# Switch experts over 48 gap-free chunks, each with its own expert's weights

**Trace summary.** How to read it: one execution, slowest core, us unless ns; L and a number is a source line. 1 busy time by engine, 2 the same in 40 slices (tenths; PEclk the granted TensorE clock), 3 DMA queues, 4 the chain that set the end, 5 groups by cost and what they waited for, 6 DMA issues and landing times. The chain is left out here.

```text
span 4458.1 us, 70637 instructions
## 1 busy us (share of the span) xinstructions
PE 3675.2 (82%) x23540; PEld 2797.3 (63%) x23540; DVE 3363.8 (75%) x6250; ACT 2559.3 (57%) x5049; POOL 1780.8 (40%) x2209
## 2 busy tenths in 40 slices
PE   0069999999399999999997778888799975559999
PEld 0049999998399999999996521111122224459999
DVE  7948888888477777777776779999777766645555
ACT  4645555554244444444444689999788874424433
POOL 5757777777133333333331012222200003534443
PEclk9999999999699999999997665555555555569999
DMA  4335455544422122222221380000111122334442
GB/s 115 100 96 144 141 139 143 138 131 124 113 85 85 62 80 91 90 90 90 88 80 53 113 333 27 30 24 24 40 44 38 45 54 63 100 101 125 131 121 82
DMA packets 263866, 420.44 MB, mean 94 GB/s; under 512 B 45467, under 2 KB 206987, under 8 KB 252655
## 3 DMA queue, kind: packets, MB, share of 16 engines
q1 hardware_dynamic: 242094, 390.70, 28.5%
q0 software_dynamic: 20480, 25.87, 1.9%
q10 hardware_dynamic: 1024, 0.54, 0.0%
HBM read 318.57 MB, written 107.48 MB: 96 GB/s over the span
## 5 line engine op out<-in xcount | busy, mean ns | idle before, releaser
L1101 POOL TENSOR_TENSOR c_ap<-c_ac,c_ap 128x420 fp32r<-128x420 f32 x340 | 406.2, 1195 | 762.0 <-ACT c_ap L1260 762.0
L726 PE MATMUL b_pA<-ab_woutT,b_ys 128*105 128x192 f32 x3840 | 689.7, 327 | 1.3 <-ACT b_ho L646 0.4
L726 PEld LDWEIGHTS b_pA<-ab_woutT,b_ys 128*105 128x105 f32 x3840 | 610.8, 171 | 12.3 <-ACT b_ho L646 3.9
L564 POOL TENSOR_TENSOR b_ys<-b_hs,b_cb 128x525 f32<-128x525 f32 x384 | 507.1, 1321 | 222.1 <-DVE b_hs L791 179.9
L1947 DVE TENSOR_REDUCE g_raw<-g_pS 128x1 f32<-128x525 f32 x816 | 549.5, 703 | 31.2 <-PE g_pS L1902 29.9
L1923 ACT ACTIVATE g_pS<-g_pS,g_stt 128x525 f32<-128x525 f32 x816 | 553.6, 775 | 19.6 <-POOL g_stt L1876 18.7
L1902 PE MATMUL g_pS<-g_qk 16*128 16x262 bf16 (+1 forms) x1536 | 461.3, 408 | 94.0 <-ACT g_pS L1923 34.0
L791 DVE TENSOR_TENSOR_SCAN b_hs<-b_ae,b_pB 128x525 f32<-128x525 f32 x384 | 479.1, 1248 | 41.2 <-ACT b_ae L665 7.3
L1260 ACT ACTIVATE c_ap<-c_ac 128x420 fp32r<-128x420 f32 x340 | 189.3, 557 | 557.0 <-DVE c_ac L1427 555.3
L1169 PE MATMUL c_pD<-cw_wd,c_ap 128*105 128x192 f32 x4080 | 440.4, 257 | 27.1 <-POOL c_ap L1101 27.1
L1169 PEld LDWEIGHTS c_pD<-cw_wd,c_ap 128*105 128x105 f32 x4080 | 425.6, 172 | 51.5 <-POOL c_ap L1101 38.6
(11 more groups left out here) (387 smaller groups left out, 7991.4 us busy)
## 6 DMA issues: line engine op xcount, KB each, us to landing
b_cb<-dram_ct SPq DMA_DIRECT2D x64, 1050.0 KB, 5.8
c_wb<-dram_wt SPq DMA_DIRECT2D x60, 840.0 KB, 9.7
b_cb<-dram_ct SPq DMA_DIRECT2D x64, 525.0 KB
dram_slots<-g_empty SPq DMA_DIRECT2D x32, 772.0 KB, 20.2
c_wb<-dram_wt SPq DMA_DIRECT2D x20, 1050.0 KB, 6.4
o_xr<-dram_slots SPq DMA_DIRECT2D x64, 258.0 KB, 4.9
dram_qk<-f_qk SPq DMA_DIRECT2D x16, 787.5 KB
g_qk<-dram_qk SPq DMA_DIRECT2D x16, 787.5 KB, 4.6
```

The source lines that it names most:

```text
L564: pool.tensor_tensor(ys[:, u % RING, :], hs[:, u % RING, :], cb[:, g % 3, u % GU, :], ALU.mult).then_inc(s["ys"], 1)
L726: ins = pe.matmul(into, ys[:, u % RING, t * TP:(t + 1) * TP], woutT[:, u % NU, :], start=(u == 0 and t % 2 == 0), stop=(u % NU == NU - 1), ...
L1101: nc.gpsimd.tensor_tensor(ap[LO][:, r, :], ac[:, r, :], ap[HI][:, r, :].bitcast(F32), ALU.subtract)\
```

**Starting point.**

| what | value |
|---|---|
| median of three runs | 4459.27 us |
| profiled execution, its span | 4458.1 us |
| PE / DVE / ACT / POOL busy over the span | 82% / 75% / 57% / 40% |
| last scatter of the routing stage | starts at 3953.98 us |
| first result of the expert stage (o_yr), last one | 3986.7 us, 4450.2 us |
| results (o_yr) in the expert stage | 128, two for each of 64 chunks |
| high parts of wi (L2308, L2309, ACT), mean | 837 ns, 834 ns |
| low part of wi (L2314, POOL), mean | 1844 ns |
| loads of one expert's weights | 384 KB + 2 x 192 KB (wi), 576 KB (wo) |

**Reference program.**

```python
normed = (x * jax.lax.rsqrt(var + EPS)) * ln_w
probs = jax.nn.softmax(normed @ w_router, axis=-1)
expert_idx = jnp.argmax(probs, axis=-1)
onehot = jax.nn.one_hot(expert_idx, E)
priority = jnp.cumsum(onehot, axis=1)              # within one batch
keep = onehot * (priority <= CAP)                  # CAP = 64 per batch and expert
pos = (priority - 1.0).astype(jnp.int32)
dispatch = keep[..., None] * jax.nn.one_hot(pos, CAP)
expert_in = jnp.einsum('bsec,bsd->becd', dispatch, normed)
h = jax.nn.relu(jnp.einsum('becd,edf->becf', expert_in, wi))    # wi: 16 x 192 x 768
expert_out = jnp.einsum('becf,efd->becd', h, wo)                # wo: 16 x 768 x 192
combined = jnp.einsum('bsec,becd->bsd', dispatch, expert_out)
return x + router_prob * jnp.where(routed[..., None], combined, normed)
```

**Patch.** The place of a token within its expert is counted over all batches instead of within each batch's 64: each expert's tokens stand without gaps (a `carry` of kept tokens, batch after batch, is added; the limit of 64 for a batch stays). The table grows by 512 rows. At the end of routing VectorE makes two lists of 48 numbers: the first row of each chunk and its expert. 48 is the most that 8400 tokens in 16 experts can need in chunks of 256; chunks left over read unused rows. SyncE reads the lists into registers and loads, for every chunk, the rows and the two weight matrices of its expert. The weights are split for every chunk, now with two raw buffers and three split sets; the low parts of `wi` move from GpSimd to VectorE, those of `wo` stay on GpSimd. The loop over pairs of experts is replaced by 48 chunks written out. The diff, cut to its core:

```diff
+    assert NCH == (NB * S - E) // CROWS + E
     semk = semaphores(nc, keep, "m_")
-    s_wr, s_wh, s_wl, s_pl = (semk(n) for n in ("s_wr", "s_wh", "s_wl", "s_pl"))
-
-    def load_weights(sp, e):
-        sp.dma_start(wi_r[:, 0, :], wi[e, 0:KA, :]).then_inc(s_wr, 16)
-        for r in range(2):
-            sp.dma_start(wi_r[r * KB:(r + 1) * KB, 1, :], wi[e, KA:D, :]).then_inc(s_wr, 16)
-        sp.dma_start(wo_r[:, :, :], wo[e].rearrange("(c p) d -> p c d", p=128)).then_inc(s_wr, 16)
-
-    def high_parts(act, e, k, wi_s, wi_t, wo_s):
-        act.wait_ge(s_wr, e * 64 + 64)
-        nc.scalar.activation(wi_s[HI][:, k, :], wi_r[:, 0, :], ACT.Copy)
-        nc.scalar.activation(wi_t[:, k, :], wi_r[:, 1, :], ACT.Copy)
-        nc.scalar.activation(wo_s[:, k, :, HI, :], wo_r[:, :, :], ACT.Copy).then_inc(s_wh, 1)
-
-    def low_parts(pool, e, k, wi_s, wi_t, wo_s):
-        pool.wait_ge(s_wh, e + 1)
-        nc.gpsimd.tensor_tensor(wi_s[LO][:, k, :], wi_r[:, 0, :], wi_s[HI][:, k, :].bitcast(F32), ALU.subtract)
-        nc.gpsimd.tensor_tensor(wo_s[:, k, :, LO, :], wo_r[:, :, :], wo_s[:, k, :, HI, :].bitcast(F32),
-                                ALU.subtract).then_inc(s_wl, 1)
-
-    def low_width(dve, e, k, wi_s, wi_t, wo_s):
-        dve.wait_ge(s_wh, e + 1)
-        low = wi_t[KB:2 * KB, k, :]
-        v.tensor_tensor(low, wi_r[KB:2 * KB, 1, :], low.bitcast(F32), ALU.subtract).then_inc(s_pl, 1)
+    s_wir, s_wor = ([semk(f"{n}{r}") for r in range(2)] for n in ("s_wir", "s_wor"))
+
+    def load_in(sp, e, r, into):
+        sp.dma_start(into[:, 0, :], wi[e, 0:KA, :]).then_inc(s_wir[r], 16)
+        for h in range(2):
+            sp.dma_start(into[h * KB:(h + 1) * KB, 1, :], wi[e, KA:D, :]).then_inc(s_wir[r], 16)
+
+    def load_out(sp, e, r, into):
+        sp.dma_start(into[:, :, :], wo[e].rearrange("(c p) d -> p c d", p=128)).then_inc(s_wor[r], 16)
...
-                    pe.matmul(pC[:, lo:hi, :], tri[:, :], oh[:, lo:hi, :], start=True, stop=False)
-                    for d in range(1, TT):
-                        ins = pe.matmul(pC[:, lo + d:hi, :], ones[:, :], oh[:, lo:hi - d, :], start=False,
-                                        stop=(d == TT - 1))
+                    pe.matmul(pC[:, q, 0:TT, :], tri[:, :], oh[:, lo:hi, :], start=True, stop=False,
+                              skip_group_check=True)
+                    for d in range(1, TT + 1):
+                        ins = pe.matmul(pC[:, q, d:TT + 1, :], ones[:, :], oh[:, lo:hi + 1 - d, :], start=False,
+                                        stop=(d == TT), skip_group_check=True)
...
             def destinations(m, st):
                 dve.wait_ge(s["cum"], at(m, 1, 1))
-                st.after(v.tensor_tensor(pr[:, :, :], pC[:, :, :], oh[:, :, :], ALU.mult))
-                st.after(v.tensor_reduce(place[:, :], pr[:, :, :], AX, ALU.add))
+                k = m % 2
+                apart = lambda x: x[:, :, :].rearrange("p (q t) e -> p q t e", q=2)
+                ahead = carry[:, k, :, :].rearrange("p q (a e) -> p q a e", a=1).broadcast_to([TP, 2, TT, E])
+                st.counted(v.scalar_tensor_tensor(carry[:, k, 1, :], pC[:, 0, TT, :], float(CAP), carry[:, k, 0, :],
+                                                  ALU.min, ALU.add))
+                st.after(v.tensor_tensor(apart(pr), pC[:, :, 0:TT, :], apart(oh), ALU.mult))
+                st.counted(v.tensor_reduce(place[:, :], pr[:, :, :], AX, ALU.add))
+                st.after(v.tensor_tensor(apart(eq), apart(oh), ahead, ALU.mult))
                 st.counted(v.tensor_scalar(over[:, :], place[:, :], float(CAP), 1.0e6, ALU.is_gt, ALU.mult))
+                st.after(v.tensor_reduce(added[:, :], eq[:, :, :], AX, ALU.add))
+                st.counted(v.scalar_tensor_tensor(carry[:, 1 - k, 0, :], pC[:, 1, TT, :], float(CAP), carry[:, k, 1, :],
+                                                  ALU.min, ALU.add))
                 st.after(v.tensor_tensor(slot[:, :], slot[:, :], place[:, :], ALU.add))
+                st.after(v.tensor_tensor(slot[:, :], slot[:, :], added[:, :], ALU.add))
                 dve.wait_ge(s_sc[m % 2], m // 2 * (16 * TW))
...
+            def chunk_list():
+
+                st = Steps(dve, s_f)
+                spare = xT[0:1, :, :].rearrange("p a l -> p (a l)")
+                left = spare[:, 0:NCH * E].rearrange("p (i e) -> p i e", e=E)
+                of, row, step = (spare[:, NCH * E + n * NCH:NCH * E + (n + 1) * NCH] for n in range(3))
+                at0 = NCH * E + 3 * NCH
+                need, upto, one = (spare[:, at0 + n * E:at0 + (n + 1) * E] for n in range(3))
+                four = spare[:, at0 + 3 * E:at0 + 7 * E].rearrange("p (e n) -> p e n", n=4)
+                total = carry[0:1, NP % 2, 0, :]
+                st.counted(v.memset(one, 1.0))
+                st.counted(v.tensor_copy(step, steps[:, :]))
+                st.after(v.tensor_tensor(four, total.rearrange("p (e a) -> p e a", a=1).broadcast_to([1, E, 4]),
+                                         least[:, :].rearrange("p (a n) -> p a n", a=1).broadcast_to([1, E, 4]), ALU.is_gt))
+                st.after(v.tensor_reduce(need, four, AX, ALU.add))
+                st.after(v.tensor_tensor_scan(upto, one, need, 0.0, ALU.mult, ALU.add))
+                across = lambda x: x.rearrange("p (a e) -> p a e", a=1).broadcast_to([1, NCH, E])
+                st.after(v.tensor_tensor(left, across(upto),
+                                         step.rearrange("p (i a) -> p i a", a=1).broadcast_to([1, NCH, E]), ALU.is_le))
+                st.after(v.tensor_reduce(of, left, AX, ALU.add))
+                st.after(v.tensor_tensor(left, left, across(need), ALU.mult))
+                st.after(v.tensor_reduce(row, left, AX, ALU.add))
+                st.after(v.tensor_tensor(row, step, row, ALU.subtract))
+                st.after(v.tensor_scalar(row, row, float(CROWS), None, ALU.mult))
+                st.after(v.scalar_tensor_tensor(row, of, float(NB * CAP), row, ALU.mult, ALU.add))
+                v.tensor_scalar(chunk[:, 0, :], row, float(SLOTS), None, ALU.min)
+                st.after(v.tensor_scalar(chunk[:, 1, :], of, float(E - 1), None, ALU.min))
...
-        CT, CE = 2, 4
-        CS = CT * 128
-        CB, NTURN = 2 * CE, E // 2
-        XR, AHEAD = CB, 4
-        assert CE * CS == NB * CAP
+        CT, CS = 2, CROWS
+        XR, AHEAD, WR = 8, 4, 3
         PARTS = ((HI, HI), (HI, LO), (LO, HI))
         xr = sb("xr", [128, XR, CT, KB + SW])
         PB, PP, PT = KB + D, KB + 2 * D, KB + 2 * D + 1
         xT = [sb(f"xT{p}", [128, 2, KT, CS], F32R) for p in range(2)]
         hT = [sb(f"hT{p}", [128, 2, FT, CS], F32R) for p in range(2)]
-        wi_s = [sb(f"wi{p}", [KA, 2, F], F32R) for p in range(2)]
-        wi_t = sb("wi_t", [2 * KB, 2, F], F32R)
-        wo_s = sb("wo", [128, 2, FT, 2, D], F32R)
-        split = wi_s, wi_t, wo_s
+        raw_i, raw_o = [wi_r, sb("wi_r", [128, 2, F])], [wo_r, sb("wo_r", [128, FT, D])]
+        wi_s = [sb(f"wi{p}", [KA, WR, F], F32R) for p in range(2)]
+        wi_t = sb("wi_t", [2 * KB, WR, F], F32R)
+        wo_s = sb("wo", [128, WR, FT, 2, D], F32R)
...
+            def expert(c):
+                return sp.value_load(chunk[0:1, 1, c:c + 1], min_val=0, max_val=E - 1)
+
+            def weights_in(c):
+                if c >= 2:
+                    sp.wait_ge(s_il, c - 1)
+                load_in(sp, expert(c), c % 2, raw_i[c % 2])
+
+            def weights_out(c):
+                if c >= 2:
+                    sp.wait_ge(s_ol, c - 1)
+                load_out(sp, expert(c), c % 2, raw_o[c % 2])
+
+            def rows(c):
+                r = c % XR
+                first = sp.value_load(chunk[0:1, 0, c:c + 1], min_val=0, max_val=SLOTS)
+                mine = slots[bass.ds(first, CS), :].rearrange("(p t) d -> p t d", p=128)
                 sp.dma_start(xr[:, r, :, 0:D], mine[:, :, 0:D]).then_inc(s_x[r], 16)
                 sp.dma_start(xr[:, r, :, D:KB + SW], mine[:, :, KA:SW]).then_inc(s_x[r], 16)
 
-            for r in range(AHEAD):
-                rows(r, r)
-            weights(1)
-
-            def body(c, i, j, last):
-                if not last or j + AHEAD < CB:
+            rows(0)
+            weights_in(1)
+            rows(1)
+            weights_out(1)
+            for c in range(2, AHEAD):
+                rows(c)
+            for c in range(2, 5):
+                weights_in(c)
+                if c < 4:
+                    weights_out(c)
+            for c in range(NCH):
+                if c + AHEAD < NCH:
+                    if c >= 4:
+                        sp.wait_ge(s_y[c % 4], c // 4 * (16 * CT))
                     sp.wait_ge(s["T"], at(c, 1, 1))
-                    sp.wait_ge(s_y[j % 4], (i * 2 + j // 4) * (16 * CT))
-                    sp.sem_inc(s_go, 1)
-                    rows(c + AHEAD, (j + AHEAD) % XR)
-                if j % CE == CE - 1 and not last:
```

(171 more changed lines are left out.)

73 lines of the change are left out of this document (27 added, 46 removed).

**Effect.** The kernel now needs 2.3% less time.

The changed kernel takes 4356.34 us (median of four runs, 4351.15 to 4358.43) against 4459.5 us before: ratio 0.9767, 95% interval 0.9753 to 0.9781. It is faster by 103 us, inside the stated range and 9 us under the predicted time.

A forecast was written before the change was run, and what follows sets the result against it. The prediction took TensorE alone to bound the expert stage: -119 us for 16 fewer chunks, +10 for load stalls, +9 for routing, +6 for the stage's start, -94 us in all, giving 4365 us, range 4340 to 4412.

The forecast's parts named there:

- TensorE stays the limit and a chunk keeps its 7.41 us: Expert stage: a chunk's matmuls do not change, so 16 fewer chunks at 7.41 us take away 119 us.
- The loads hide, with 10 us of stalls allowed: Expert stage: 1.96 MB a chunk, DMA share about 0.88, about two chunks of lead; 0.2 us a chunk, 10 us.
- The other engines' busy sums all fit into a chunk's 7.41 us: Expert stage, weights split every chunk: DVE (VectorE) about 6.0 us, ACT (ScalarE) 5.1, POOL (GpSimd) 4.6; all fit.
- Routing costs 9 us more: Routing: about five more DVE (VectorE) steps for each of eight pairs, up to 0.33 us each, about 9 us.
- the list of chunks passes behind the last scatters: End of routing: the list's some fourteen short steps should mostly be hidden behind the last scatters; no time added.
- 6 us for the start of the expert stage: Start of expert stage: register reads and a second expert's weights needed after one chunk, 6 us more.
- the forecast sum of -94 us: Whole kernel: -119 for fewer chunks, +10 stalls, +9 routing, +6 stage start, giving -94 us.

**Why the prediction was right.**

The change made the kernel 103 us faster, 4459.5 to 4356.3 us, because TensorE, which alone sets the pace of the expert stage, works on 48 chunks instead of 64. From the first transpose to the last product that stage fell from 480.6 to 363.6 us, 117.0 us less, against 16 chunks of 7.42 us, 118.7 us. The kernel before cut down to 48 chunks and nothing else gained 112 us; the changed code given 64 chunks lost all of the gain and 12 us more. The rest of the change is the price, not part of the gain.

- **TensorE stays the limit and a chunk keeps its 7.41 us.** Right: 7.43 us, with TensorE busy 299.8 of 300 us.
- **The loads hide, with 10 us of stalls allowed.** The mechanism held, the size was too large: the stage lost about 2 us, all of it at its start. With nearly all weight loads taken out, and the passes of VectorE and GpSimd kept apart by one wait, the kernel took 4357.2 us, no less than with them. The DMA share was 0.93 where 0.88 was forecast. The room is small: 384 KB more for each chunk cost 38 us, with the queue at 292 GB/s.
- **The other engines' busy sums all fit into a chunk's 7.41 us, so splitting the weights for every chunk is free.** The sums were right: 6.1 us for VectorE, 4.9 for ScalarE and 4.7 for GpSimd, where 6.0, 5.1 and 4.6 were forecast. The "so" was missing a step, and that it did no harm was luck. VectorE's new 0.96 us pass and GpSimd's 2.70 us pass, both over SBUF operands, take 3.7 us when they meet. With the loads left out ScalarE no longer waited for one at the start of the stage; from there on the two passes met chunk after chunk, VectorE became the limit at 8.62 us a chunk and the kernel took 4408 us; one wait that keeps them apart brought 4357 us. The changed kernel avoids this by its timing only: ScalarE's copies release VectorE's passes first and GpSimd's as those end. The Trainium skill has the rule in "SBUF — State Buffer", section "Who interferes with whom": a VectorE instruction with two SBUF inputs contends with a GpSimd instruction that reads SBUF, over a pair of ports that works as an exclusive lock. The trace agrees: 3.70 us against 0.96 + 2.70, and passes with a PSUM input kept their length. By the same section of the Trainium skill issue order decides who is blocked; the recorded starts here don't show it, for VectorE's pass started 0.25 us first and was the one to take 3.7 us, while in the kernel before one that started 0.05 us first kept its 0.95 us and GpSimd's took 2.57 us instead of 1.84.
- **Routing costs 9 us more, and the list of chunks passes behind the last scatters.** Routing's last scatter began 6.2 us later. The seven steps from pair to pair took 4.8 us more, the last pair's places 1.2, the last ten scatters 1.4 (two of them 1.7 and 1.6 us instead of 0.96, beside VectorE's work on the list); the stage had started 1.2 us earlier. So the list was hidden but for 1.4 us, and with the list left out the last ten scatters took as long as before. The 6.2 us come from one pair of traces: in two other kernels with the old routing the last scatter began at 3955.8 and 3956.7 us instead of 3954.0.
- **6 us for the start of the expert stage.** Too large: 1.2 us up to the first transpose, nearly all of it the register reads ahead of the first load (0.27 us each, the first up to 0.74). The stage's loss of 2 us belongs here too: in its first 41.6 us TensorE was busy 37.2 us instead of 39.6, and waited 4.1 us for rows, those of the second chunk above all, which now stand behind the second weights in the queue.
- **The end of the kernel was not in the sum.** It gave back 5.6 us (9.1 to 14.7 us after the last product). A loop or written-out code, register reads and the loads' traffic are ruled out; it came with 48 chunks in old and new code, with 56 in the new, and with 64 in neither. The cause is open.

The errors against the forecast sum of -94 us are -8 for stalls, -3 for routing, -5 for the start and +6 for the end, together -10: measured -104 between the profiles.

**What to carry to other kernels.**

Where one engine is full in a stage, price a change by that engine's work for one unit and ask of the others only whether they still fit, DMA by bytes against its measured ceiling. But busy sums are not enough for VectorE and GpSimd: passes of both over SBUF operands held each other up wherever they met here, and timing alone may decide whether they do. Where each has such a pass per turn, fix their order by a wait, and measure what it costs: in the kernel without loads it took nothing from TensorE, while with the loads and fixed numbers in place of the list three of four runs lay 7 to 10 us higher, for a reason that is open. Without it the kernel with fixed numbers took 4352 us in two runs and 4405 and 4408 us in two others; that the passes met in the slower ones fits, but is not shown.

**What the runs showed of the hardware.**

- VectorE's 128x768 subtraction of SBUF operands took 3.7 us beside GpSimd's 128x1152 one and 0.96 us alone; taking loads away from the DMA queue made the kernel 52 us slower through this. Once, in the kernel before, it was GpSimd that was held up: 128x768 in 2.57 us instead of 1.84, beside a 64x768 pass of VectorE.
- The core's plain loads with scatters beside them levelled at 292 GB/s (with 1.5 KB rows added) and 302 GB/s (with 3 KB rows added); the changed kernel runs with 274 GB/s, and TensorE is busy 299.8 of 300 us.
- A step over 768 elements on a single partition took 0.94 us on VectorE, as long as 128x768 over all partitions, and the two GpSimd scatters that began during such steps with two SBUF inputs (L2655 and L2658 of the changed kernel) took 1.7 and 1.6 us instead of 0.96.
- The stretch from the last output's computation to the end differed by 6 to 7 us between kernels that differ in the number of chunks alone: 7.9 us with 64 and 14.1 with 48 in the old code, 7.2 with 64 and 13.5 with 48 in the new.
